# Cross attention heads in pairs, each head's products in its own 32 rows of the matmul array

### What does this kernel compute?

```python
# q = layernorm(x[b]), k = v = ctx[b], each 128 x 256; 8 heads of 16 rows
qh = q.reshape(B, h, dq, Lq)          # dq = 16, Lq = 256
kh = k.reshape(B, h, dq, Lk)          # Lk = 256
vh = v.reshape(B, h, dv, Lk)
qk = jnp.einsum('bhdq,bhdl->bhql', qh, kh) * scale
sm = jax.nn.softmax(qk, axis=-1)
ret = jnp.einsum('bhql,bhdl->bhdq', sm, vh)
x = x + jnp.tanh(g_xattn[0]) * gamma * ret.reshape(B, Dv, Lq)
```

### Which lines change?

The heads are taken in the order 0, 2, 4, 6, 1, 3, 5, 7, two at a time. The two heads of a pair lie in different groups of 32 partitions, and each product now reads only the 32 partitions of its head, from the same masked copies; the products of the two heads alternate and go to the two banks of `xring`. A pair is one unit: maxima in steps 0, 4, 5 and 6, exponents in steps 7 to 10, where before single heads stood in steps 0, 3 to 6 and 7 to 12. A pair waits until both banks have been read. Readers wait for both heads of a pair. The first blocks, computed ahead of the pipeline, keep the full products, in the new order.

```diff
--- before.py
+++ after.py
@@ -433,11 +433,11 @@
         FU = FT // 2
 
 
-        EARLY = {0: ("smax", 0), 1: ("ffn", 0), 2: ("ffn", 1), 3: ("ffn", 2),
-                 4: ("smax", 3), 5: ("smax", 5), 6: ("smax", 7),
-                 8: ("sexp", 1), 11: ("sexp", 5), 12: ("sexp", 7)}
-        LATE = {0: ("smax", 1), 3: ("smax", 2), 4: ("smax", 4), 5: ("smax", 6),
-                7: ("sexp", 0), 8: ("sexp", 2), 9: ("sexp", 3), 10: ("sexp", 4), 11: ("sexp", 6)}
+
+        ORDER = [0, 2, 4, 6, 1, 3, 5, 7]
+        EARLY = {0: ("smax", 0), 1: ("ffn", 0), 2: ("ffn", 1), 3: ("ffn", 2), 4: ("smax", 1), 5: ("smax", 2),
+                 6: ("smax", 3)}
+        LATE = {7: ("sexp", 0), 8: ("sexp", 1), 9: ("sexp", 2), 10: ("sexp", 3)}
 
 
         AWAKE = {(True, True): ({0: 6, 5: 8, 7: 8}, {4: 3, 6: 6, 14: 10, 15: 10}),
@@ -462,7 +462,7 @@
         xring = [tbank[1], tbank[0]]
 
         def xbank(kind, u):
-            return xring[{"ffn": 2 + u, "smax": u if u < 2 else FU + u, "sexp": FU + NU + u, "z": FU + 2 * NU}[kind] % 2]
+            return xring[1 if kind == "z" else u % 2]
 
         xb16 = obank[:, :].bitcast(F16).rearrange("p (a k t) -> p a k t", a=2, k=KC)
         hbank = [slot[i // 2][:, 512 * (i % 2):512 * (i % 2) + TS] for i in range(4)]
@@ -595,7 +595,8 @@
                 if u == 0:
                     pool.wait_ge(qk_split, n + 1)
                     pool.sem_inc(pool_waited, 1)
-                nc.gpsimd.tensor_scalar(dst[:, u, :], src[:, :], hmask[:, u:u + 1], 0.0, ALU.mult,
+                h = ORDER[u]
+                nc.gpsimd.tensor_scalar(dst[:, h, :], src[:, :], hmask[:, h:h + 1], 0.0, ALU.mult,
                                         ALU.add).then_inc(done, 1)
 
             def keep_rows(n):
@@ -722,21 +723,34 @@
                 pe.wait_ge(ctx_copied, n + 1)
                 turn(csb, ctx_turned)
 
-            def scores_max(n, u, banks=None):
+            def scores_max(n, u, banks):
 
                 pe.wait_ge(q_high_masked, HA * n + u + 1)
-                bank = banks[u % len(banks)] if banks else xbank("smax", u)
-                ring = len(banks) if banks else 2
-                if banks is None and u == 1:
-                    pe.wait_ge(z_read, n)
-                elif banks is None and u in (2, 3):
-                    pe.wait_ge(ffn_read, FU * (n - 1) + u)
-                elif u >= ring:
-                    pe.wait_ge(max_ready, NU * n + u + 1 - ring)
+                bank = banks[u % len(banks)]
+                if u >= len(banks):
+                    pe.wait_ge(max_ready, NU * n + u + 1 - len(banks))
                 for t in range(2):
-                    last = mm(bank[:, t * 256:t * 256 + 256], qmh[:, u, t * P:(t + 1) * P], kh[:, :],
+                    last = mm(bank[:, t * 256:t * 256 + 256], qmh[:, ORDER[u], t * P:(t + 1) * P], kh[:, :],
                               start=True, stop=True)
                 last.then_inc(smax_filled, 1)
+
+            def pair_max(n, p):
+
+                pe.wait_ge(q_high_masked, HA * n + 2 * p + 2)
+                if p == 0:
+                    pe.wait_ge(z_read, n)
+                elif p == 1:
+                    pe.wait_ge(ffn_read, FU * n)
+                else:
+                    pe.wait_ge(max_ready, NU * n + 2 * p)
+                for t in range(2):
+                    for i in range(2):
+                        h = ORDER[2 * p + i]
+                        r = slice(32 * (h // 2), 32 * (h // 2) + 32)
+                        last = mm(xring[i][:, t * 256:t * 256 + 256], qmh[r, h, t * P:(t + 1) * P], kh[r, :],
+                                  start=True, stop=True)
+                        if t == 1:
+                            last.then_inc(smax_filled, 1)
 
             def turn_max(n):
                 pe.wait_ge(max_ready, NU * n + NU)
@@ -746,25 +760,45 @@
                     last = nc.tensor.transpose(mbank[:, t * P:(t + 1) * P], msb[:, t, :], identf[:, :])
                 last.then_inc(max_turned, 1)
 
-            def scores_exp(n, u, banks=None):
-
-                j, par = u // 2, u % 2
+            def scores_exp(n, u, banks):
+
+                h = ORDER[u]
+                j, par = h // 2, h % 2
                 pe.wait_ge(q_low_masked, HA * n + u + 1)
-                bank = banks[u % len(banks)] if banks else xbank("sexp", u)
-                ring = len(banks) if banks else 2
+                bank = banks[u % len(banks)]
                 if u == 0:
                     pe.wait_ge(mT_ready, n + 1)
-                if u >= ring:
-                    pe.wait_ge(pA_ready, NU * n + u + 1 - ring)
+                if u >= len(banks):
+                    pe.wait_ge(pA_ready, NU * n + u + 1 - len(banks))
                 r = slice(32 * j, 32 * j + 32)
                 for t in range(2):
                     dst = bank[:, t * 256:t * 256 + 256]
                     key = slice(t * P, (t + 1) * P)
-                    mm(dst, kh[:, key], qmh[:, u, :], start=True, stop=False)
-                    mm(dst, kh[:, key], qml[:, u, :], start=False, stop=False)
-                    mm(dst, kl[:, key], qmh[:, u, :], start=False, stop=False)
+                    mm(dst, kh[:, key], qmh[:, h, :], start=True, stop=False)
+                    mm(dst, kh[:, key], qml[:, h, :], start=False, stop=False)
+                    mm(dst, kl[:, key], qmh[:, h, :], start=False, stop=False)
                     last = mm(dst, sel[r, par, :], mT[r, :], start=False, stop=True)
                 last.then_inc(sexp_filled, 1)
+
+            def pair_exp(n, p):
+
+                pe.wait_ge(q_low_masked, HA * n + 2 * p + 2)
+                if p == 0:
+                    pe.wait_ge(mT_ready, n + 1)
+                else:
+                    pe.wait_ge(pA_ready, NU * n + 2 * p)
+                heads = [ORDER[2 * p + i] for i in range(2)]
+                for t in range(2):
+                    key = slice(t * P, (t + 1) * P)
+                    for term in range(4):
+                        for i, h in enumerate(heads):
+                            r = slice(32 * (h // 2), 32 * (h // 2) + 32)
+                            lhs, rhs = [(kh[r, key], qmh[r, h, :]), (kh[r, key], qml[r, h, :]),
+                                        (kl[r, key], qmh[r, h, :]), (sel[r, h % 2, :], mT[r, :])][term]
+                            last = mm(xring[i][:, t * 256:t * 256 + 256], lhs, rhs, start=(term == 0),
+                                      stop=(term == 3))
+                            if t == 1 and term == 3:
+                                last.then_inc(sexp_filled, 1)
 
             def columns_a(n, what):
 
@@ -790,7 +824,7 @@
                 elif bank is None and u >= 2:
                     pe.wait_ge(ffn_read, FU * n + u - 1)
                 if has_a and u < 2:
-                    pe.wait_ge(max_ready, NU * (n + 1) + u + 1)
+                    pe.wait_ge(max_ready, NU * (n + 1) + 2)
                 if bank is None:
                     bank = xbank("ffn", u)
                 for w, base in ((wg, 0), (wu, 256)):
@@ -942,9 +976,9 @@
 
             def extra(b, kind, k, has_a):
                 if kind == "smax":
-                    scores_max(b + 2, k)
+                    pair_max(b + 2, k)
                 if kind == "sexp":
-                    scores_exp(b + 2, k)
+                    pair_exp(b + 2, k)
                 if kind == "ffn":
                     ffn_up(b + 1, k, None, has_a)
 
@@ -1219,9 +1253,10 @@
                 fn(mT[:, :], mbank[:, 0:2 * P], ACT.Copy, scale=-1.0).then_inc(mT_ready, 1)
 
             def exp_a(n, u, banks=None):
-                act.wait_ge(sexp_filled, NU * n + u + 1)
+                act.wait_ge(sexp_filled, NU * n + (u + 1 if banks else u // 2 * 2 + 2))
                 bank = banks[u % len(banks)] if banks else xbank("sexp", u)
-                fn(pA[:, u // 2, u % 2, :, :].rearrange("p t q -> p (t q)"), bank[:, :],
+                h = ORDER[u]
+                fn(pA[:, h // 2, h % 2, :, :].rearrange("p t q -> p (t q)"), bank[:, :],
                    ACT.Exp, scale=0.25 / UP2).then_inc(pA_ready, 1)
 
             def tanh_gate(n, u, bank=None):
@@ -1263,7 +1298,8 @@
 
             def extra(b, kind, k):
                 if kind == "sexp":
-                    exp_a(b + 2, k)
+                    exp_a(b + 2, 2 * k)
+                    exp_a(b + 2, 2 * k + 1)
                 if kind == "ffn":
                     tanh_gate(b + 1, k)
 
@@ -1495,9 +1531,9 @@
                 last.then_inc(qk_split, 1)
 
             def max_a(n, u, banks=None):
-                dve.wait_ge(smax_filled, NU * n + u + 1)
+                dve.wait_ge(smax_filled, NU * n + (u + 1 if banks else u // 2 * 2 + 2))
                 bank = banks[u % len(banks)] if banks else xbank("smax", u)
-                c = 32 * (u // 2) + u % 2
+                c = 32 * (ORDER[u] // 2) + ORDER[u] % 2
                 nc.vector.reduce_max(msb[:, :, c:c + 1].rearrange("p t a -> p (t a)"),
```

(3 more changed lines are left out.)

### What did one profiled run look like?

One profiled execution on the slowest core, in us unless ns is written; L12 is line 12 of the kernel. 1 busy time (PEld: TensorE's weight loads), 2 busy tenths in 40 slices (PEclk: granted clock), 3 DMA queues, 4 the chain that ended last, 5 costly groups with the idle time before them and its releaser, 6 DMA issues.

```text
span 774.6 us, 15667 instructions
## 1 busy us (share of the span) xinstructions
PE 579.8 (75%) x5563; PEld 410.4 (53%) x5615; DVE 561.9 (73%) x1172; ACT 416.8 (54%) x758; POOL 271.3 (35%) x431
## 2 busy tenths in 40 slices
PE   0694486888797888887978867752199999989924
PEld 0353243645445555454545455541188798878824
DVE  4576725868768788788787677645679899989813
ACT  0254122675567566765765676750276586767600
POOL 3000403313215243243241212110327778878540
PEclk9896567799899999999999999985599999999975
DMA  6300000655454344344464458760738889989542
GB/s 208 114 2 0 1 0 2 140 79 90 76 82 93 76 82 93 76 88 81 81 103 69 84 102 117 139 114 8 244 99 252 215 236 242 257 228 257 125 59 91
DMA packets 176412, 87.23 MB, mean 113 GB/s; under 512 B 139083, under 2 KB 168226, under 8 KB 176354
## 3 DMA queue, kind: packets, MB, share of 16 engines
q1 hardware_dynamic: 167521, 74.41, 40.8%
q0 software_dynamic: 8832, 12.06, 8.4%
HBM read 43.46 MB, written 9.44 MB: 68 GB/s over the span
## 4 chain that ended last, share of the span: by engine, by line
PE 26%; DVE 22%; issue 14%; POOL 13%; ACT 9%; DMA 7%; DVEq 4%; POOLq 2%; SPq 2%; ACTq 0%
DVE nmx L1566 6%; POOL ysum L678 6%; ACT p16f L1261 4%; PE slot L837 3%; PE slot L707 3%; PE obank L926 3%; DMA fa_flat<-xrows,scratch 2%; POOL qm_flat L598 2%; DMA ysum<-stage,scratch 2%; DVEq L1891 2%; POOL th_flat L669 2%; PE tbank L737 2%; PE tbank L778 1%; DVE fa_flat L1530 1%; POOL fa_flat L669 1%
## 5 line engine op out<-in xcount | busy, mean ns | idle before, releaser
L1261 ACT ACTIVATE p16f<-slot,nb,qsc 128x1024 f16<-128x1024 f32 x128 | 154.2, 1205 | 75.2 <-POOL nb L618 74.8
L1566 DVE TENSOR_REDUCE nmx<-slot 128x1 f32<-128x1024 f32 x128 | 155.3, 1220 | 36.6 <-PE slot L837 35.4
L618 POOL TENSOR_SCALAR nb<-nmx,qsc 128x1 f32<-128x1 f32 x128 | 34.2, 267 | 228.8 <-DVE nmx L1566 216.4
L678 POOL DMA_INDIRECT ysum<-stage,scratch x46 | 82.1, 1785 | 42.2 <-DVE stage L1898 20.0
L837 PE MATMUL slot<-kT_flat,qT 128*128 128x512 bf16 x204 | 69.8, 405 | 22.8 <-ACT p16f L1261 17.7
L926 PE MATMUL obank<-wah_flat 128*128 128x256 f16 x522 | 73.1, 284 | 0.0
L586 POOL TENSOR_TENSOR rstd<-ve,neg_half 128x1 f32<-128x1 f32 x32 | 17.6, 550 | 148.3 <-DVE ve L1469 126.7
L1392 ACT ACTIVATE ex_flat<-slot,scratch 128x256 f32<-128x256 f32 x115 | 55.3, 481 | 3.1 <-PE slot L707 3.0
L926 PEld LDWEIGHTS obank<-wah_flat 128*128 128x128 f16 x522 | 49.5, 102 | 12.7 <-issue 3.3
L1370 ACT ACTIVATE stage<-obank 128x1024 f16<-128x1024 f16 x23 | 23.6, 1024 | 56.3 <-PE obank L1089 56.3
L848 PEld LDWEIGHTS obank<-vint,scratch 128*128 128x128 f16 x1024 | 42.0, 97 | 16.8 <-DMA scratch<-p16f 4.8
(11 more groups left out here) (355 smaller groups left out, 1495.7 us busy)
## 6 DMA issues: line engine op xcount, KB each, us to landing
scratch<-in_L_ffn_w_dram SPq DMA_DIRECT2D x46, 640.0 KB, 4.5
scratch<-p16f SPq DMA_TRANSPOSE x128, 3.1
cs_flat<-in_ctx_dram SPq DMA_DIRECT2D x1, 1024.0 KB, 6.2
xs<-in_x_dram SPq DMA_DIRECT2D x1, 1024.0 KB, 8.7
ysum<-scratch SPq DMA_DIRECT2D x1, 1024.0 KB, 4.6
xrows<-xr SPq DMA_DIRECT2D x8, 128.0 KB, 2.0
cs_flat<-ysum SPq DMA_DIRECT2D x2, 512.0 KB, 4.3
out_dram<-qm_flat SPq DMA_DIRECT2D x8, 128.0 KB, 1.8
```

The lines of the kernel that those rows point to most:

```text
L618: nc.gpsimd.tensor_scalar(nb[:, s:s + 1], nmx[:, s:s + 1], qsc[:, s:s + 1], LN_P, ALU.mult, ALU.add).then_inc(bias_ready, 1)
L678: nc.gpsimd.indirect_dma_start(out=ysum[:, :], out_offset=bass.IndirectOffsetOnAxis(ap=row_i[:, h, i:i + 1], axis=0), in_=ysb[i % 2][:, h, ...
L1261: fn(p16[:, s % NP, :], slot[s % 2][:, :], ACT.Exp, scale=qsc[:, s:s + 1], bias=nb[:, s:s + 1], accum_out=sm[:, s:s + 1]).then_inc(exp_rea ...
L1566: nc.vector.tensor_reduce(nmx[:, s:s + 1], slot[s % 2][:, :], op=ALU.max, axis=AX.X, negate=True).then_inc(negmax_ready, 1)
```

### What were the times without the change?

| | before |
|---|---|
| median of 3 runs | 779.93 us (777.07 to 781.37) |
| profiled execution, its time and span | 776.37 us, 774.6 us |
| TensorE matmul busy | 579.8 us (75%) |
| VectorE busy | 561.9 us (73%) |
| ScalarE busy | 416.8 us (54%) |
| GpSimd busy | 271.3 us (35%) |
| mean granted TensorE clock | 0.887 of full |

### What happened to the run time?

The kernel now needs 0.9% more time.

The change made the kernel slower: 787.2 us (784.5 to 787.7, 4 runs) against 780.0 (777.1 to 781.4), a ratio of 1.009 with a 95% interval of 1.0053 to 1.0127. The prediction was 768.

What follows compares the result with a forecast made beforehand. The prediction took VectorE as the limit in steps 4 to 6 and TensorE as nearly full from step 8; savings of 1.0, 1.09 and 0.71 us, put at 2 us in six blocks, took 12 us off 779.9, giving 768 us, range 756 to 782.

Steps and rivals of the forecast that it cites:

- A pair costs 0.9 to 1.8 us of TensorE instead of 2.5: Exponent pairs from step 8: 16 products take 1.8 us one after another or 0.9 side by side; two heads took 2.5.
- ScalarE and VectorE leave only 2 us a body of the 6 saved, 12 us in all: TensorE gets back 6 us a block, but ScalarE and VectorE soon limit; 2 us in each of six blocks remain.
- 1.0 us from step 8: Saving counted from step 8 on, where TensorE is nearly full, before ScalarE exponents and VectorE's query rounding take over.
- 1.09 us of exponents: Exponents end in step 10, so the two standing before the score exponent of step 11 go, 1.09 us.
- 0.71 us of a wait: The column sums, which waited 0.71 us for the last exponent, wait no more.
- The column sums wait no more, which shortens step 12: With the exponents ending in step 10, the column sums lose their 0.71 us wait for the last exponent.
- Regrouping the maxima costs nothing: Steps 4 to 6, VectorE the limit: same eight maxima, one later, the last still ending step 6; no effect expected.
- The clock may fall to 1.2 GHz, the time then 790 us; chance of a slowdown 0.10: Steps 8 to 12: fewer, narrower products lower TensorE's clock, 2 us a block more; slower by over 0.5% given 0.10.
- the rival: TensorE's clock falls to 1.2 GHz in steps 8 to 12, about 790 us; slower by over 0.5% given 0.10.

### Why was the prediction wrong?

The main cause of the slowdown is TensorE's granted clock. The change put 80 products over 32 rows into each body (the work of one block) in place of 80 products of which 64 were over 128 rows, and the mean clock of bodies 1 to 4 fell from 0.95 to 0.85. The number that shows it: with the change untouched and 88 unread 128-row products added a body in TensorE's idle places, the clock was 0.98 and the time 771.6 us, against 787.2 for the change and 780.0 before. In the profiled executions the six bodies took 308.6 us before, 315.0 with the change and 304.6 with the added products, so the lower clock cost some 10.4 us.

That it is the rows, and not the idle time, two runs show that keep the schedule and waits of the change. With products over 128 rows, TensorE had the full clock through the exponent pairs of the body looked at, busy 11.32 of 11.90 us, and steps 0 to 2 came back from 11.22 us at 0.70 of the clock to 9.50 at 1.00. With 32-row products and both heads of a pair in the same 32 rows, so that nothing overlaps, TensorE was busy 20.30 of 20.40 us in the pairs at 0.50 of the clock, and the kernel took 838.3 us. The new places have a smaller part in it: with products over 128 rows in them, steps 7 to 12 had 0.88 of the clock over six bodies, against 0.97 before and 0.77 with the change, and that kernel took 789.0 us.

Point by point (a step is one head of the second cross attention, 16 a body):

- **A pair costs 0.9 to 1.8 us of TensorE instead of 2.5.** Right: 0.98 us at 2.4 GHz. The switch from 128 rows to 32 and back, read from a spacing of 0.20 and 0.21 us instead of 0.11, is gone inside the pair. The Trainium skill says in "TensorEngine Tiling (Array Packing)", Key Properties, that changing the tiling mode drains the array; the trace agrees by those spacings.
- **ScalarE and VectorE leave only 2 us a body of the 6 saved, 12 us in all.** Too much, even if the clock is kept. Its terms, 1.0 us from step 8, 1.09 us of exponents and 0.71 us of a wait, add up to 2.8 and were put at 2; with the idle places filled, steps 7 to 12 of six bodies took 117.9 us against 125.6 before, 7.7 us less. But 3.3 of that is one body in which the kernel before had 0.85 of the clock; the five bodies with the full clock in both kernels saved 4.4 us, 0.9 each (20.04 us against 20.72 in three of them).
- **The column sums wait no more, which shortens step 12.** The wait went, but the sums themselves ran at 1.2 GHz in every body, 3.4 to 3.6 us instead of 1.93. TensorE had stood idle for 1.50 and 1.15 us just ahead of them in the body shown, waiting for ScalarE.
- **Regrouping the maxima costs nothing.** Wrong. With only the maxima in pairs, steps 3 to 6 took 13.90 us a body at the full clock; with only the exponents in pairs, and the maxima single, 12.94 at the full clock. That is 1.0 us a body, of which 0.80 is a wait: both maxima of a pair are read before TensorE does the feed-forward products, and VectorE then has no maximum to read until they are done. Against the kernel before, which had 0.87 of the clock in these steps, it shows as 83.5 us in six bodies against 81.1.
- **The clock may fall to 1.2 GHz, the time then 790 us; chance of a slowdown 0.10.** This is the step that failed: the sum put nothing for the clock. The mechanism was named, and its time was 3 us off, but it got a tenth of the chances, and only steps 8 to 12 were thought of. The profile spoke for more: the kernel before already issued unread 128-row products in several steps, and its clock still fell to half for a part of steps 4 to 6 of the body that was looked at (0.82 of full over 9.60 us). So the clock was not safe, and by the prediction's own count the change takes away some 6 us of TensorE's work a body and narrows the rest of these products.
- Steps 0 to 2, of which the prediction says nothing, cost most: 63.6 us against 58.6 in six bodies, as the feed-forward products there ran partly at half the clock.

The sum, over six bodies: +5.0 us in steps 0 to 2, +2.4 in steps 3 to 6, -0.9 in steps 7 to 12, together 6.4; the medians are 7.2 us apart. The nearness of 790 to 787.2 is in part luck, as the rival had its loss in steps 8 to 12, and there the six bodies gained a little.

Two things are open. Each half of the change alone costs as much as the whole or more (maxima alone in pairs 792.3 us, exponents alone 786.3): the clock rows show where it fell in each run, but not the rule. And the kernel before was not run with unread products in its own low places, so what the pairs are worth at the full clock is not shown. An estimate from the rows of three bodies: steps 3 to 12 take 12.94 + 20.72 = 33.7 us with single heads and 13.90 + 20.04 = 33.9 in pairs, all at the full clock. By that the pairs earn nothing there, and what the 771.6 us are below the kernel before may be owed to the unread products and not to the pairs.

### What carries over to other kernels?

Where a kernel depends on TensorE's full clock, its products over 128 rows may be what holds it: before making them fewer or narrower, read the clock row of every stage, also the stages that the change does not touch. Judge such a change together with unread wide products in the places that it leaves idle, each put where TensorE waits anyway; here that turned 0.9% slower into 1.1% faster. Run the kernel before with such products as well, which was not done here, or the gain cannot be put down to the change. And a first filling that leaves one low stretch can leave the whole gain there: with steps 5 to 12 filled and steps 0 to 2 not, the kernel took 781.2 us. Last, compare stages at the same clock: against the kernel before the regrouped maxima seemed to cost 0.4 us a body, at the same clock they cost 1.0.

### What did the runs show of the hardware?

- TensorE can be all but fully busy by the profile and still be granted 1.2 GHz: 20.30 of 20.40 us busy at 0.50 with products mostly over 32 rows; the same pairs over 128 rows had 11.32 of 11.90 us busy at 1.00, and the kernel before 18.66 of 20.72 us busy at 1.00 in steps 7 to 12. The Trainium skill says in "TensorE: Matmul & The Clock Gate", What's actually happening, that "the default state is throttled, and activity releases the throttle". Taken as busy time, that rule does not hold in this run; the measurement decides.
- Products in different 32 rows and different PSUM banks ran two at a time: four in 0.39 us at 2.4 GHz, against 0.60 with both heads in the same rows.
- Few products went with a large fall: with the maxima alone in pairs, 16 products over 32 rows in place of 16 over 128 rows a body, the clock in steps 0 to 2 of the body shown was 0.70 instead of 1.00; with the same pairs over 128 rows (and the exponents in pairs too) it was 1.00.
